# Edge first layer of one group computed in the opening of a graph network kernel

**Profile.** The page is one execution under the profiler, slowest core; times in us unless marked ns, Lnnn a source line. Parts: engine busy times, 40 slices in busy tenths (PEclk is TensorE's granted clock), DMA queues, the critical chain, the costliest instruction groups (busy, mean ns, idle before and its releaser), DMA issues. The chain is left out here.

```text
span 829.7 us, 14468 instructions
## 1 busy us (share of the span) xinstructions
PE 786.0 (95%) x4537; PEld 679.9 (82%) x4538; DVE 516.8 (62%) x887; ACT 453.4 (55%) x800; POOL 450.2 (54%) x381
## 2 busy tenths in 40 slices
PE   4879999999999999999999999999999985999998
PEld 3658888888888888888888878888888874899998
DVE  3346666566665566566656457778788866655563
ACT  2425555545454555444555467776766674747570
POOL 1377777777777777777777135555445460200000
PEclk9889999999999999999999989999999995999999
DMA  6689999999999999999999866666655532012101
GB/s 178 201 252 334 350 327 338 316 339 345 335 326 342 332 326 326 329 345 335 332 333 332 321 228 224 234 219 221 218 202 204 203 128 101 1 28 101 51 25 32
DMA packets 66430, 201.47 MB, mean 243 GB/s; under 512 B 9826, under 2 KB 17554, under 8 KB 66402
## 3 DMA queue, kind: packets, MB, share of 16 engines
q1 hardware_dynamic: 40266, 118.12, 40.2%
q0 software_dynamic: 25024, 81.94, 29.7%
q10 hardware_dynamic: 1112, 1.06, 0.5%
HBM read 155.93 MB, written 45.14 MB: 242 GB/s over the span
## 5 line engine op out<-in xcount | busy, mean ns | idle before, releaser
L119 POOL DMA_INDIRECT pre<-table_dst,idx x157 | 173.9, 1107 | 49.4 <-issue 47.5
L436 POOL DMA_INDIRECT from_src<-table_src,idx x157 | 156.8, 999 | 51.8 <-issue 46.9
L355 POOL TENSOR_TENSOR hvT_lo<-hv,hvT_hi 128x1024 fp32r<-128x1024 f32 x40 | 99.3, 2484 | 115.0 <-ACT hvT_hi L350 115.0
L567 PE MATMUL p_h<-eaT_hi,w_hi 128*128 128x512 f32 (+1 forms) x320 | 137.2, 429 | 1.7 <-DVE eaT_lo L492 1.7
L516 DVE TENSOR_TENSOR pre<-pre,from_src 128x512 f32<-128x512 f32 (+1 forms) x157 | 99.2, 693 | 46.8 <-DMA from_src<-table_src,idx 46.6
L567 PE MATMUL p_h<-eaT_lo,w_hi 128*128 128x512 f32 (+1 forms) x320 | 126.8, 396 | 0.0
L567 PE MATMUL p_h<-eaT_hi,w_lo 128*128 128x512 f32 (+1 forms) x320 | 126.4, 395 | 0.0
L530 DVE TENSOR_TENSOR h_lo<-h_full,h_hi 128x512 fp32r<-128x512 f32 (+1 forms) x80 | 54.4, 680 | 100.2 <-ACT h_full L471 100.0
L576 PEld LDWEIGHTS p_h<-ident,pre 128*128 128x128 f32 x628 | 79.7, 142 | 27.8 <-DVE pre L516 7.0
L576 PE MATMUL p_h<-ident,pre 128*128 128x128 f32 x628 | 96.0, 276 | 5.9 <-DVE pre L516 5.8
L470 ACT ACTIVATE h_hi<-p_h 128x512 fp32r<-128x512 f32 (+1 forms) x80 | 47.1, 588 | 96.1 <-PE p_h L576 96.1
(11 more groups left out here) (217 smaller groups left out, 1698.2 us busy)
## 6 DMA issues: line engine op xcount, KB each, us to landing
h_val<-hv_st SPq DMA_DIRECT2D x40, 512.0 KB, 4.6
z_gate<-zg_st SPq DMA_DIRECT2D x40, 512.0 KB, 7.8
hv<-h_val SPq DMA_DIRECT2D x40, 512.0 KB, 4.4
gate<-z_gate SPq DMA_DIRECT2D x40, 512.0 KB, 3.3
ea<-in_edge_attr_dram SPq DMA_DIRECT2D x39, 512.0 KB, 7.2
raw<-in_L_ffn_W_dram SPq DMA_DIRECT2D x16, 512.0 KB, 4.6
pre<-table_dst,idx POOLq DMA_INDIRECT x157, 6.4
from_src<-table_src,idx POOLq DMA_INDIRECT x157, 6.7
```

The lines of the kernel that those rows point to most:

```text
L119: pool.indirect_dma_start(pre[b][0:n, t, :], None, table_dst, bass.IndirectOffsetOnAxis(ap=idx[b][0:n, t:t + 1], axis=0)).then_inc(got_dst ...
L355: nc.gpsimd.tensor_tensor(hvT_hl[b % 2][1][:], hv[b][:], hvT_hl[b % 2][0][:], ALU.subtract).then_inc(hv_lo, 1)
L436: pool.indirect_dma_start(from_src[b][0:n, t, :], None, table_src, bass.IndirectOffsetOnAxis(ap=idx[b][0:n, T + t:T + t + 1], axis=0)).the ...
L567: nc.tensor.matmul(p_h1[c][:, 0:w], w1_hl[wp][:, k, c * P:(c + 1) * P], eaT_hl[b % 2][dp][:, k, 0:w], start=n == 0, stop=False)
```

**Timings so far.**

| what | value |
|---|---|
| time, median of three | 830.07 us |
| profiled execution | span 829.7 us |
| TensorE busy | 786.0 us, 95% |
| VectorE, ScalarE, GpSimd busy | 516.8, 453.4, 450.2 us |
| stretch 36 to 56 us (opening of the edge pass) | TensorE busy 15.01 of 20, granted clock 0.74, DMA share 0.81 |
| stretch 56 to 460 us (edge pass) | TensorE busy 401.18 of 404, clock 1.00, DMA share 0.96 |
| stretch 460 to 490 us (its end) | TensorE busy 28.66 of 30, clock 0.89, DMA share 0.76 |

**Task.**

```python
def _L0_gnn_ref(x, edge_index, edge_attr, W1f, b1f, W2f, b2f, W1m, b1m, W2m, b2m, ...):
    src, dst = edge_index[0], edge_index[1]
    h = jnp.concatenate([x[dst], x[src], edge_attr], axis=1)             # 20000 x 768
    gate = sigmoid(_bn(silu(h @ W1f + b1f) @ W2f + b2f, g_int, beta_int))  # mean over all edges
    msg = gate * (silu(h @ W1m + b1m) @ W2m + b2m)
    agg = segment_sum(msg, dst, num_segments=N)
    return relu(x + _bn(agg, g_bn, beta_bn))
x = x + _L0_gnn_ref(_layernorm(x), ...)
x = x + _L0_ffn_ref(_layernorm(x), ...)       # top 2 of 8 experts, 256 -> 512 -> 256
```

**Patch.** The group before the short one (the last full group) gets its features loaded first, ahead of group 0. In the opening TensorE transposes them and computes the four chunks of the first layer; ScalarE copies the banks to SBUF, into the buffers `hv2` and `hv3`, which only the message pass uses. At the end of the edge pass TensorE puts the transposed row sums of that group alone in the banks, VectorE adds the kept chunks, and silu reads the sum from SBUF. Between these TensorE computes the short group's first layer, whose features are transposed a group earlier. The loads of `hv2` and `hv3` for the message pass are issued later.

```diff
+    EARLY = NF - 1
+    assert NG == NF + 1 and EARLY % 4 == 2
...
+                    load_ea(sp, EARLY, 1)
                     load_ea(sp, 0, 0)
...
+        early_h1 = [buf[:, k, :] for buf in hv[2:4] for k in range(KF)]
...
-                        if not (last and b >= 2):
-                            sp.wait_ge(eaT_psum, KF * g + KF)
+                        if not (last and b != 1):
+                            sp.wait_ge(eaT_psum, KF * (g + 1) + KF)
                             load_ea(sp, g + 2, b % 2, last and b == 1)
...
+                    sp.wait_ge(eaT_psum, KF)
                     load_ea(sp, 1, 1)
...
                     for b in range(4):
-                        load_hidden(sp, b, b)
+                        if b < 2:
+                            load_hidden(sp, b, b)
                         load_gates(sp, b, b)
                         step(NQUAD - 1, b, last=True)
+                        if b == 2:
+
+                            for n in (2, 3):
+                                load_hidden(sp, n, n)
...
+                    def keep_early(chunks):
+                        for c in chunks:
+                            act.wait_ge(early_psum, c + 1)
+                            nc.scalar.copy(early_h1[c], p_h1[c][:]).then_inc(early_kept, 1)
...
+                        early = last and b == 2
                         for k in range(KF):
-                            act.wait_ge(h1_psum, C * g + k + 1)
+                            if early:
+                                act.wait_ge(early_sum, k + 1)
+                                pre_act = early_h1[k]
+                            else:
+                                act.wait_ge(h1_psum, C * g + k + 1)
+                                pre_act = p_h1[k][:, 0:w]
...
+                        if last and b == 1:
+                            ea_hi(NF, 0, LAST)
+                        elif not (last and b >= 2):
+                            ea_hi(g + 2, (b + 1) % 2)
...
-                    ea_hi(0, 0)
+                            nc.scalar.activation(hv_st[b % 2][:, k, 0:w], pre_act, ACT.Silu).then_inc(hv_ok, 1)
+
+                    ea_hi(0, 1)
+                    keep_early(range(KF))
+                    ea_hi(1, 0)
+                    keep_early(range(KF, C))
...
+                        if last and b == 2:
+                            for c in range(C):
+                                dve.wait_ge(h1_psum, C * g + c + 1)
+                                nc.vector.tensor_tensor(early_h1[c], p_h1[c][:], early_h1[c],
+                                                        ALU.add).then_inc(early_sum, 1)
...
+                    def bank_free(g, c):
+                        if c < KF:
+                            pe.wait_ge(silu_ok, KF * g - KF + c + 1)
+                        else:
+                            pe.wait_ge(hv_ok, KF * g - KF + c - KF + 1)
+
+                    def first_layer(par, c, w, alone=False):
                         n = 0
                         for k in range(KF):
                             for wp, dp in PASSES:
-                                nc.tensor.matmul(p_h1[c][:, 0:w], w1_hl[wp][:, k, c * P:(c + 1) * P],
-                                                 eaT_hl[b % 2][dp][:, k, 0:w], start=n == 0, stop=False)
+                                last = nc.tensor.matmul(p_h1[c][:, 0:w], w1_hl[wp][:, k, c * P:(c + 1) * P],
+                                                        eaT_hl[par][dp][:, k, 0:w], start=n == 0,
+                                                        stop=alone and n == 5)
                                 n += 1
-
-                    def add_rows(g, b, c, short):
+                        return last
...
+                    def add_rows(g, b, c, short, alone=False):
                         rows = tiles(short)
                         if c == 0:
                             pe.wait_ge(summed_ok, T * g + len(rows))
                         for t, n in rows:
                             last = nc.tensor.matmul(p_h1[c][:, t * TE:t * TE + n],
                                                     pre[b][0:n, t, c * P:(c + 1) * P], ident[0:n, 0:n],
-                                                    start=False, stop=t == len(rows) - 1, is_transpose=True)
+                                                    start=alone and t == 0, stop=t == len(rows) - 1,
+                                                    is_transpose=True)
                         last.then_inc(h1_psum, 1)
...
                         if first and b == 0:
-
+                            pe.wait_ge(eaT_lo, KF * 2)
                             for c in range(C):
-                                first_layer(g, b, c, True, w)
-                            transpose_ea(1, 0, 1)
+                                pe.wait_ge(early_kept, c + 1)
+                                first_layer(b % 2, c, G)
+                            transpose_ea(0, 1)
                             for c in range(C):
                                 add_rows(g, b, c, False)
-                            second_layer(g, w, True)
+                            second_layer(g, G, True)
                             return
+                        if last and b == 2:
+                            for c in range(C):
+                                bank_free(g, c)
+                                add_rows(g, b, c, False, alone=True)
+                            pe.wait_ge(eaT_lo, KF * NG)
+                            for c in range(C):
+                                pe.wait_ge(early_sum, c + 1)
+                                first_layer(0, c, LAST)
+                            second_layer(g, G)
+                            return
+                        if last and b == 3:
+                            for c in range(C):
+                                add_rows(g, b, c, True)
+                            second_layer(g, LAST)
+                            return
+                        pe.wait_ge(eaT_lo, KF * (g + 1) + KF)
                         for c in range(C):
-                            if c == KF and not short:
-                                transpose_ea(g + 1, i + (b == 3), (b + 1) % 4, last and b == 2)
-                            first_layer(g, b, c, False, w)
-                            add_rows(g, b, c, short)
-                        second_layer(g, w)
-
-                    transpose_ea(0, 0, 0)
-                    pe.wait_ge(w1_split, 2)
+                            if c == KF and last and b == 1:
+                                transpose_ea(i, 3, True)
+                            elif c == KF:
+                                transpose_ea(i + (b == 3), (b + 1) % 4)
+                            bank_free(g, c)
+                            first_layer(b % 2, c, G)
+                            add_rows(g, b, c, False)
+                        second_layer(g, G)
+
+                    def early_group():
+
+                        pe.wait_ge(ea_in[1], 16)
+                        for k in range(KF):
+                            for t, n in tiles(False):
+                                last = nc.tensor.transpose(p_eaT[k][:, t * TE:t * TE + n],
+                                                           ea[1][0:n, t, k * P:(k + 1) * P], ident[0:n, 0:n])
+                            last.then_inc(eaT_psum, 1)
+                        pe.wait_ge(w1_split, 2)
+                        pe.wait_ge(eaT_lo, KF)
+                        for c in range(C):
+                            if c == KF:
+                                transpose_ea(0, 0)
+                            first_layer(1, c, G, alone=True).then_inc(early_psum, 1)
+
+                    early_group()
```

More of the change, by code:

```diff
@@ L378, in gnn_moe @@
             (counted, active_ok, eaT_psum, eaT_hi, eaT_lo, summed_ok, h1_psum, silu_ok, h_lo_ok,
-             hv_ok, zg_psum, zg_copied, zg_stats, gather_free) = sems(
+             hv_ok, zg_psum, zg_copied, zg_stats, gather_free, early_psum, early_kept, early_sum) = sems(
                 s, "counted", "active_ok", "eaT_psum", "eaT_hi_s", "eaT_lo_s", "summed_ok", "h1_psum",
-                "silu_ok", "h_lo_ok", "hv_ok", "zg_psum", "zg_copied", "zg_stats", "gather_free")
+                "silu_ok", "h_lo_ok", "hv_ok", "zg_psum", "zg_copied", "zg_stats", "gather_free",
+                "early_psum", "early_kept", "early_sum")
             with nc.Block(no_gpsimd_drain=True) as block:
@@ L445, in _, with ea_hi @@
                 def _(act):
-                    def ea_hi(g, par, w=G):
+                    def ea_hi(n, par, w=G):
                         for k in range(KF):
-                            act.wait_ge(eaT_psum, KF * g + k + 1)
+                            act.wait_ge(eaT_psum, KF * n + k + 1)
                             nc.scalar.copy(eaT_hl[par][0][:, k, 0:w], p_eaT[k][:, 0:w]).then_inc(eaT_hi, 1)
+                    def keep_early(chunks):
+                        for c in chunks:
+                            act.wait_ge(early_psum, c + 1)
```

(46 more changed lines are left out.)

**Estimate beforehand.** TensorE was taken to bound the edge pass, with VectorE's row sums close behind. The opening counted as free; the end gained 2.1 us and 2 us more, less 1 us for the clock: 3 us, so 827.0 us, range 824.7 to 829.4.

**Effect.** Run time stayed within half a per cent, up by 0.41%.

The changed kernel takes 834.35 us (median of 20 runs, 832.04 to 837.36), the kernel before 831.55 us (20 runs, 829.0 to 834.23). The ratio is 1.0041, with a 95% interval of 1.0027 to 1.0055: about 3.4 us slower (2.8 us between the two medians), where 3 us faster was forecast. The profiled execution has a span of 831.8 us against 829.7.

The account below looks back on a forecast made before the run.

Parts of the forecast that it names:

- The step that failed: Group before the last full group, end of edge pass: 32-row transposes replace full ones, saving 0.7 us.
- The opening: Start of edge pass: 24 more products, some 7 us, fall largely into TensorE's idle time; costs nothing, may give back 1 us.
- The end: End of edge pass: second layer of last full group 2.1 us earlier, then 2 us more; next stage about 4 us earlier.
- The clock term: Last full group's second layer: narrow products ahead pull the clock down, up to 2.4 us lost; 1 us taken off.
- The strongest way to the other side: Opening: extra 512 KB load delays every gather about 2 us; with the clock loss nothing is left, 831.5 us; no separate chance.

**Why the prediction was wrong.**

It took the change at the end of the edge pass as 4 us won, less 1 us for the clock, and the opening as free. It gave 827.0 us where 834.35 was measured, 0.4% above the kernel before.

**The main cause: a load that the change left behind its use.** The change transposes the features of the last, short group one group earlier, but leaves their load where it stood in SyncE's order. There it stands behind a store and two loads of 512 KB each. The load was issued at 458.27 us and TensorE wanted it at about 462.1, 3.9 us later. It took 8.4 us to land, so TensorE idled 4.57 us, and the next nine or so products ran at 1.2 GHz. That group took 17.5 us in place of 11.0, and 10.6 in the kernel where the load comes in time. With this load alone issued 10 us earlier (into the other buffer) the kernel took 827.74 us, a ratio to the kernel before of 0.9956, and with the load left and its use put back by one step 826.16 us, a ratio of 0.994. Either takes the whole loss away and more.

**The step that failed** reads "The group before saves 0.7 us, because 32-row transposes replace full ones." It counted the work moved into that group and put what the work waits for at nothing, without a reason. In place of 0.7 us saved the group lost 6.5 us; with the load in time it saved 0.4 (10.6 against 11.0). The trace of the kernel before had the number:

```profile
457.42 0.49 SPq L112 DMA_DIRECT2D ea<-in_edge_attr_dram  x1
...
472.75 0.31 PE L554 MATMUL p_eaT<-ident,ea 32*128 32x32 f32 x2
```

The same 32 KB were issued there at 457.42, landed 11.7 us later (`ea<-in_edge_attr_dram SPq DMA_DIRECT2D x1, 32.0 KB, 11.7`), and were used at 472.75, with 3.6 us to spare. A use 10.6 to 11 us earlier could only be late. The prediction looked for waits at places where waits stood already.

The Trainium skill (DMA: Bandwidth & Descriptors, Anatomy of one DMA) gives a fixed cost of about 2 us for a DMA and a small term for the bytes, on the path that GpSimd issues. For 32 KB that estimate would be 2.1 us, and these runs show more for a load from SyncE among others: 4.7 to 11.7 us over the kernel before, the changed one and its variants, with the DMA engines 94% busy or more while it was under way. The same page of the Trainium skill (Issuing engines are not separate DMA queues) says that DMAs of all engines run on the same 16 DMA engines and interleave. The changed kernel's trace agrees: from 450 to 470 us the packets of SyncE's queue took 48.4% of the engines' time and those of GpSimd's gathers 34.2%.

**The opening was right.** The step was that 24 more products there cost nothing and may give back 1 us. With the opening alone the kernel took 830.19 us, a ratio to the kernel before of 0.9985 (0.9967 to 1.0003). The wait before the second group's rows fell from 2.71 to 0.78 us in the changed kernel, and another of 1.74 us came before the third's, whose rows arrived late.

**The end was right too, once the load came in time.** It was expected that the second layer of the last full group starts 2.1 us earlier and the next stage 4 us earlier. From the end of the group before to the start of the next stage the kernel before needs 14.5 us and the changed one 10.7. With the load in time the second layer came 3.0 us earlier, counted from the first product of the group before (15.7 us behind it, 18.7 in the kernel before), and the next stage 4.2 us earlier (21.3 against 25.5). With the end alone, without the early group's products, the kernel took 826.02 us, a ratio of 0.9952, which is 4.0 us.

**The clock term** (up to 2.4 us, 1 us taken) had about the right size for its place: the second layer of the last full group took 4.5 us (480.91 to 485.44), where the kernel before takes 2.9 (476.69 to 479.55), 1.7 us more. But the slow clock came a second time, behind the idle stretch: about nine products 0.43 us apart in place of 0.23, some 2 us with the transposes among them.

**The strongest way to the other side** was named as the extra 512 KB that delays the gathers. It was the wrong one: with that load and everything else of the opening, and the old end, nothing was lost (830.19 us).

**What to carry to other kernels.**

When work moves earlier, move its loads with it, and check each one: take from the trace its issue, its landing and its first use, and subtract the shift from the slack between the last two. Use the landing time measured in that stretch and at that place in the issuing order: 32 KB took 4.7 to 11.7 us here, and in three traces (the kernel before, the changed one and the one with the megabyte put behind) they landed 0.2 to 0.6 us after the large transfer issued just ahead of them. An idle stretch of TensorE of 4.6 us cost 6.9 us here, as the clock fell behind it; one of 1.0 us cost 1.1.

Moving an operation within one engine's chain gives nothing if it still stands ahead of what the next engine waits for: a VectorE statistic of 0.6 us, moved from before four additions to between them and the subtractions that follow, gave 0.1 us.

**What the runs showed of the hardware.**

A load of 32 KB took 11.7 us from issue to landing in the kernel before, 11.0 us with the old end behind the new opening, and 8.4, 8.9 and 9.4 us in three kernels with the new end; in all five 1 MB of other loads was issued just ahead of it. It took 6.4 us with that megabyte moved behind it, and 4.7 to 5.6 us in the five kernels that issued it some 10 us earlier, ahead of such loads. The DMA engines were 94% busy or more each time.

Within one burst of SyncE's queue the transfers landed in about the order of their issue. In the changed kernel 512 KB (`h_val`) took 5.6 us, the next 512 KB (`hv`) 7.3, the next (`gate`) 9.3, the 32 KB behind them 8.4, and 512 KB behind those (`z_gate`) 8.7. In the kernel before the same five took 8.4, 11.3, 12.0, 11.7 and 11.5 us. The time of the small load followed its place and not its size.

TensorE kept 2.4 GHz over idle stretches of 1.04 us amid full-width products and of 1.74 and 1.81 us in the opening, where the four products behind took 0.66 us each time, as they did behind one of 0.78 us. It fell to 1.2 GHz over one of 4.57 us. With no idle stretch over 1.04 us just ahead, but with about 3 us of 32-column products, it fell in five of six traces; with the same products 256 columns wide it fell in none of three. The second layer started no later for the wide ones (5.15 us after the transposes of the row sums began, against 5.14 in the kernel with the early load). Why one of the six kept its clock stays open.
